# Inverse roots of all norms by a power and one Newton step on GpSimd

**Profile.** One profiled execution on the slowest core, in us unless ns is written; L12 is line 12 of the kernel. 1 busy time (PEld: TensorE's weight loads), 2 busy tenths in 40 slices (PEclk: granted clock), 3 DMA queues, 4 the chain that ended last, 5 costly groups with the idle time before them and its releaser, 6 DMA issues. The chain is left out here.

```text
span 1579.7 us, 32733 instructions
## 1 busy us (share of the span) xinstructions
PE 1201.6 (76%) x11892; PEld 831.8 (53%) x11892; DVE 1161.8 (74%) x2338; ACT 671.2 (42%) x1532; POOL 566.8 (36%) x759
## 2 busy tenths in 40 slices
PE   2786659999998765538999993888888328999991
PEld 1453424444443533327988881444444228888881
DVE  7656766777772578777888774999899576788774
ACT  1452115666667365525555551111111124565550
POOL 6313410000000266413444442565657412544440
PEclk9997889999999887859999996999999658999996
DMA  4001840343300144312111113101110011111115
GB/s 148 1 1 40 132 109 10 52 56 47 42 2 1 58 134 137 104 54 65 47 40 45 41 41 117 41 27 37 31 34 14 16 59 47 44 43 43 43 41 170
DMA packets 63555, 87.58 MB, mean 55 GB/s; under 512 B 10658, under 2 KB 43490, under 8 KB 63330
## 3 DMA queue, kind: packets, MB, share of 16 engines
q1 hardware_dynamic: 53794, 63.77, 16.2%
q0 software_dynamic: 7488, 20.46, 4.1%
q10 hardware_dynamic: 2176, 2.10, 0.4%
HBM read 63.29 MB, written 22.81 MB: 55 GB/s over the span
## 5 line engine op out<-in xcount | busy, mean ns | idle before, releaser
L1432 ACT ACTIVATE ex_gelu<-ps,ex_biases 128x128 f32<-128x128 f32 x624 | 178.4, 369 | 202.5 <-PE ps L1389 202.5
L838 DVE TENSOR_REDUCE at_max_pieces<-ps 128x1 f32<-128x512 f32 (+3 forms) x384 | 189.9, 550 | 65.6 <-PE ps L686 50.3
L1389 PE MATMUL ps<-ex_gelu_parts,ex_weights 128*128 128x128 f16 x3744 | 223.2, 220 | 0.0
L820 ACT ACTIVATE expert_weights<-ps 128x512 f32<-128x512 f32 (+3 forms) x384 | 173.1, 491 | 114.1 <-PE ps L699 75.6
L1389 PEld LDWEIGHTS ps<-ex_gelu_parts,ex_weights 128*128 128x128 f16 x3744 | 213.5, 98 | 0.0
L1467 DVE COPY ex_weights<-expert_weights 128x2048 f16 (+1 forms) x234 | 199.8, 881 | 0.7 <-issue 0.7
L1365 POOL DMA_INDIRECT moe_out<-ex_out,slot_outputs x78 | 88.9, 1140 | 238.1 <-DVE ex_out L1502 238.1
L1359 POOL DMA_INDIRECT ex_rows<-moe_rows,slot_tokens x78 | 129.9, 1665 | 96.7 <-POOLq L1054 59.7
L150 POOL TENSOR_TENSOR newton<-rstd 128x4 f32<-128x4 f32 x36 | 10.5, 293 | 385.9 <-DVE rstd L144 383.9
L683 PE MATMUL ps<-expert_weights 96*128 96x512 bf16 (+3 forms) x384 | 117.9, 337 | 23.3 <-DVE at_max_pieces L838 16.0
L1389 PE MATMUL ps<-ex_yT,ex_weights 128*128 128x128 f16 x1872 | 121.2, 223 | 15.9 <-DVE ex_yT L1477 15.5
(11 more groups left out here) (249 smaller groups left out, 2198.6 us busy)
## 6 DMA issues: line engine op xcount, KB each, us to landing
ew_raw<-in_L_ffn_W SPq DMA_DIRECT2D x32, 512.0 KB, 3.7
expert_weights<-qk_parts SPq DMA_DIRECT2D x96, 128.0 KB, 6.8
qk_parts<-pr_parts SPq DMA_DIRECT2D x16, 384.0 KB, 2.5
moe_rows<-rt_rows SPq DMA_DIRECT2D x8, 512.0 KB, 3.0
re_expert_rows<-moe_out SPq DMA_DIRECT2D x16, 256.0 KB, 2.7
re_rotation<-in_c_rotation SPq DMA_DIRECT2D x16, 256.0 KB, 2.6
co_rows<-moe_out SPq DMA_DIRECT2D x16, 256.0 KB, 4.8
w_natural<-in_L_ffn_w SPq DMA_DIRECT2D x2, 1024.0 KB, 7.8
```

The lines of the kernel that those rows point to most:

```text
L820: nc.scalar.activation(E[:, (s * NU + u) % 2, hh, j * P:GW], ps[:, SB + n % NSB, j * P:GW], ACT.Exp, scale=HD ** -0.5).then_inc(ex.sem, 1)
L838: nc.vector.tensor_reduce(mx[:, s % 2, hh * BT + i, bk:bk + 1], ps[:, max_bank(c), 0:width(pieces[n])], AX.X, ALU.max).then_inc(mxd.sem, 1)
L1389: last = pe.matmul(bank[:, mo * P:(mo + 1) * P], w[:, pw, k, mo * P:(mo + 1) * P], act[:, pa, k, :], start=(k == 0 and n == 0), stop=(k == ...
L1432: last = nc.scalar.activation(g32[:, n, c, :], bank[:, c * P:(c + 1) * P], ACT.Gelu, bias=bb[:, par, n, c:c + 1], scale=scale)
```

**Timings so far.**

- measured time, median of 3 runs: 1579.6 us (1579.08 to 1581.08)
- span of the profiled execution: 1579.7 us
- TensorE matmul, busy: 1201.6 us (76%)
- VectorE, busy: 1161.8 us (74%)
- ScalarE, busy: 671.2 us (42%)
- GpSimd, busy: 566.8 us (36%)
- mean granted TensorE clock: 0.900
- retention stage, about 960 to 1240 us: TensorE 216.0, VectorE 242.1, GpSimd 168.1 us busy

**Computes.**

```python
def _layernorm(x, axis=-1, eps=1e-05):
    m = jnp.mean(x, axis=axis, keepdims=True)
    v = jnp.var(x, axis=axis, keepdims=True)
    return (x - m) / jnp.sqrt(v + eps)
...
    # inside _L1_attn_ref (retention, 16 heads of 16 channels)
    mu = jnp.mean(yg, axis=-1, keepdims=True)
    var = jnp.var(yg, axis=-1, keepdims=True)
    yn = (yg - mu) / jnp.sqrt(var + EPS)
    yn = yn.reshape(B * T, C) * gn_weight[None] + gn_bias[None]
...
    x = x + 0.5 * _L0_ffn_ref(_layernorm(x), ...)    # dense, 1024 hidden
    x = x + _L0_attn_ref(_layernorm(x), ...)         # causal attention, 16 heads
    x = x + 0.5 * _L0_ffn_ref(_layernorm(x), ...)
    x = x + 0.5 * _L1_ffn_ref(_layernorm(x), ...)    # 8 experts, top 2
    x = x + _L1_attn_ref(_layernorm(x), ...)         # retention with decay
    x = x + 0.5 * _L1_ffn_ref(_layernorm(x), ...)
```

**Modification.** The guess from the bits of the number is gone from VectorE. GpSimd takes the variance to the power -0.5 with an instruction of two tensors, the second being a small tensor filled with -0.5 at the start, and refines the result by one Newton step in place of three. The instruction on VectorE that writes the variance now signals GpSimd itself.

```diff
@@ layer_norm_steps: aggregate @@
         link(ins)
-
-        v, r = m.var[:, 0:n], m.rstd[:, 0:n]
-        link(nc.vector.tensor_scalar(v, m.mv[:, 0:n, 1], EPS, 1.0 / (scale * scale), ALU.add, ALU.mult))
-        return guess_root(nc, link, v, r)
+        return nc.vector.tensor_scalar(m.var[:, 0:n], m.mv[:, 0:n, 1], EPS, 1.0 / (scale * scale), ALU.add, ALU.mult)
...
-def guess_root(nc, link, v, r):
-
-    link(nc.vector.tensor_scalar(r.bitcast(I32), v.bitcast(I32), 1, None, ALU.arith_shift_right))
-    return nc.vector.tensor_scalar(r.bitcast(I32), r.bitcast(I32), -1.0, float(0x5f3759df), ALU.mult, ALU.add)
-
-
-def refine_root(nc, link, v, r, t):
-
-    for step in range(3):
-        link(nc.gpsimd.tensor_tensor(t, r, r, ALU.mult))
-        link(nc.gpsimd.tensor_tensor(t, t, v, ALU.mult))
-        link(nc.gpsimd.tensor_scalar(t, t, -0.5, 1.5, ALU.mult, ALU.add))
-        ins = nc.gpsimd.tensor_tensor(r, r, t, ALU.mult)
-        if step < 2:
-            link(ins)
-    return ins
+def refine_root(nc, link, v, r, t, power):
+
+    link(nc.gpsimd.tensor_tensor(r, v, power[:, 0:v.shape[1]], ALU.pow))
+    link(nc.gpsimd.tensor_tensor(t, r, r, ALU.mult))
+    link(nc.gpsimd.tensor_tensor(t, t, v, ALU.mult))
+    link(nc.gpsimd.tensor_scalar(t, t, -0.5, 1.5, ALU.mult, ALU.add))
+    return nc.gpsimd.tensor_tensor(r, r, t, ALU.mult)
...
@@ quantize_phase, gpsimd @@
+            nc.gpsimd.memset(m.power[:], -0.5).then_inc(cleared.sem, 1)
+            pool.wait_ge(cleared.sem, 1)
...
@@ routing_phase, vector @@
-                link(v.tensor_scalar(var_[:, first:end], mv[:, first:end, 1], EPS, 1.0 / (YS * YS), ALU.add, ALU.mult))
-                guess_root(nc, link, var_[:, first:end], rstd_[:, first:end]).then_inc(var.sem, 1)
+                v.tensor_scalar(var_[:, first:end], mv[:, first:end, 1], EPS, 1.0 / (YS * YS), ALU.add, ALU.mult).then_inc(var.sem, 1)
...
@@ retention_phase, vector @@
-                    if last is not None:
+                    if last is not None and step == 4:
+                        last.then_inc(g["guessed"].sem, 1)
+                    elif last is not None:
                         link(last)
-                if i + 1 < N or 0 <= o < N:
-                    guess_root(nc, link, roots[:, 0, rooted(i)], roots[:, 1, rooted(i)]).then_inc(g["guessed"].sem, 1)
...
@@ macaron @@
+        m.power = sb("root_power", [P, 1 + NH], F32)
```

More of the change, by code:

```diff
@@ L212, in _ @@
         def _(pool):
+            nc.gpsimd.memset(m.power[:], -0.5).then_inc(cleared.sem, 1)
+            pool.wait_ge(cleared.sem, 1)
             nc.gpsimd.memset(m.over.Kp[QK:QK + PARTS], 1.0).then_inc(cleared.sem, 1)
-            pool.wait_ge(cleared.sem, 1)
+            pool.wait_ge(cleared.sem, 2)
             nc.gpsimd.memset(m.over.V[:, :, :, HD:HP], 0.0).then_inc(cleared.sem, 1)
-            pool.wait_ge(cleared.sem, 2)
+            pool.wait_ge(cleared.sem, 3)
             nc.gpsimd.memset(m.over.V[:, :, :, HD:HD + 1], 1.0).then_inc(cleared.sem, 1)
             pool.wait_ge(var.sem, 1)
-            refine_root(nc, linker(pool, pchain), m.var[:, 0:GT], m.rstd[:, 0:GT], m.nt[:, 0:GT]).then_inc(rstd.sem, 1)
+            refine_root(nc, linker(pool, pchain), m.var[:, 0:GT], m.rstd[:, 0:GT], m.nt[:, 0:GT], m.power).then_inc(rstd.sem, 1)
         @block.scalar
@@ L342, in root @@
                 pool.wait_ge(var.sem, var.at(g + 1))
-                refine_root(nc, link, m.var[:, 0:GT], m.rstd[:, 0:GT], m.nt[:, 0:GT]).then_inc(rstd.sem, 1)
+                refine_root(nc, link, m.var[:, 0:GT], m.rstd[:, 0:GT], m.nt[:, 0:GT], m.power).then_inc(rstd.sem, 1)
             def bias(g):
@@ L1290, in _ @@
                 pool.wait_ge(var.sem, var.at(n + 1))
-                refine_root(nc, link, var_[:, first:end], rstd_[:, first:end], work[:, first:end]).then_inc(rstd.sem, 1)
+                refine_root(nc, link, var_[:, first:end], rstd_[:, first:end], work[:, first:end], m.power).then_inc(rstd.sem, 1)
             for g in range(1, NG, 2):
@@ L1848, in _ @@
                 last = norm_step(0, step, alone=True)
-                if last is not None:
+                if step == 4:
+                    last.then_inc(g["guessed"].sem, 1)
+                elif last is not None:
                     link(last)
-            guess_root(nc, link, roots[:, 0, 0:1], roots[:, 1, 0:1]).then_inc(g["guessed"].sem, 1)
             norm_end(0)
@@ L1933, in _ @@
             pool.wait_ge(g["guessed"].sem, 1)
-            refine_root(nc, link, *(roots[:, n, 0:1] for n in range(3))).then_inc(g["rooted"].sem, 1)
+            refine_root(nc, link, *(roots[:, n, 0:1] for n in range(3)), m.power).then_inc(g["rooted"].sem, 1)
             pool.wait_ge(g["loaded"].sem, 16 * NLOAD)
@@ L1939, in _ @@
                     pool.wait_ge(g["guessed"].sem, i + 2)
-                    refine_root(nc, link, *(roots[:, n, rooted(i)] for n in range(3))).then_inc(g["rooted"].sem, 1)
+                    refine_root(nc, link, *(roots[:, n, rooted(i)] for n in range(3)), m.power).then_inc(g["rooted"].sem, 1)
                     pool.wait_ge(g["rooted"].sem, i + 2)
```

**Estimate beforehand.** The prediction took roots on GpSimd to hold up VectorE, and TensorE behind it. Savings of 5 (projection), 4 (feed-forward), 8 (retention) and 1 us (routing) made -18, less 4 for overlap: 1566 us, range 1554 to 1578.

**Effect.** Run time went down by 1.0%.

The changed kernel takes 1561.9 us (1561.5 to 1562.3) against 1579.3 us before: the ratio is 0.9895, 95% interval 0.9879 to 0.9911. It is 17.5 us faster. The profiled executions span 1560.3 and 1579.7 us.

What follows compares the result with a forecast made beforehand.

Steps and rivals of the forecast that it cites:

- a shorter root on GpSimd would shorten the kernel: In all roots: one power replaces two Newton steps (2.57 us) and the guess; a root ends 1.4 to 2.0 us earlier.
- The power was put at 0.6 to 1.2 us: GpSimd's new power instruction: likely duration 0.6 to 1.2 us, with no profile row giving one.
- A power of 6 us, the forecast's case for a slower kernel: Slow power on GpSimd at 17 columns: kernel about 1630 us; slower by over 0.2% given chance 0.13.
- Retention was to give 8 us: Retention steps: about 0.4 us in each of some 14, 1.5 us in each of the last two; 8 us saved.
- The feed-forward was to give 4 us: Feed-forward stages: of VectorE's 15.1 us of waits, TensorE and later elementwise work give some back; 4 us saved.
- The 5 us for the projection: q/k projection: most of VectorE's 6.4 us of waits before the normalised tile goes; 5 us saved with the guesses.
- 4 us were taken off for GpSimd's work moved earlier: GpSimd's long elementwise work, moved earlier, overlaps and slows other VectorE work; 4 us off the gain.
- The forecast of -14 us: Whole kernel: the stage savings sum to -18 us, less 4 us for GpSimd's overlap, giving 1565.6 us.
- Routing gave 1.8 us in place of 1: Routing stage: forecast to save 1 us.

**Why the total came close while several of its terms did not.**

**The main cause.** The gain of 17.5 us comes from the twelve roots of four columns in the two feed-forward stages and around the projection. VectorE works in order, so while it waits for a root it also holds back the elementwise pieces that TensorE and ScalarE need next. In one root of the first feed-forward, the time from the variance to the finished root fell from 4.88 to 2.37 us. The waits for these roots fell from 21.5 to 6.7 us in all. The stages with these roots take 19.1 us less in the profiled executions, which are 19.4 us apart. With the new root in these places alone the kernel took 1559.0 us against 1580.9 us; with it in retention alone it took 1581.7 us against 1581.7.

**That a shorter root on GpSimd would shorten the kernel: right.** With one more Newton step behind the power in these twelve places, the time rose from 1559.0 to 1568.2 us, and VectorE's waits for them from 6.8 to 15.7 us. With the guess computed on VectorE all the same, it rose to 1567.8 us. So the chain carries a part of 9.2 us at least, and the guess costs time too, though only 2.9 us of its 8.8 show in the profile where these roots are. The two leave 3.9 of the 21.9 us; with one more Newton step the chain was still 0.66 us shorter than the old one (3.57 against 4.23 us), and neither run puts that back.

**The power was put at 0.6 to 1.2 us: wrong for the seventeen columns it was meant for.** There it took 3.07 us; with four columns it took 1.10 us, so the number held there by luck. The estimate was one for all widths, taken from no row; the neighbouring product of 17 columns (0.22 us) said nothing of a power. A power of 6 us, the forecast's case for a slower kernel, did not come, but half of it was enough to leave retention without a gain.

**Retention was to give 8 us, 0.4 us in each of 14 steps and 1.5 in each of two (8.6 when added up): this step failed.** It gave nothing (283.6 us before, 284.5 after). First, at 17 columns the power takes what it replaces: the root ends 4.34 us after the variances are ready, and before it ended 4.32 us after the guess's start. Second, a shorter root did not help by itself at the one length that was run. With the guess and one Newton step (two left out) the kernel took 1566.5 us, 7.5 us more than with three steps. Its root ended 1.60 us after the variances, where the forecast comes to about 2.0 to 2.6; one of just that length was not run. The idle 0.36 us ahead of the norm, which stood in about two of three steps, was indeed saved, but the sum of the rotated queries and keys, now beside GpSimd's work, took 1.05 us instead of 0.69, the cast of the normalised tile 1.87 instead of 0.77, and a steady step 17.07 us instead of 15.98.

**The feed-forward was to give 4 us: mis-sized.** Its two stages take 14.5 us less (104.8 to 97.3 and 120.8 to 113.8). The forecast counted VectorE's 15.1 us of waits there as mostly paid back elsewhere. They were not: 10.6 us of waits went, and eight guesses of about 0.4 us are another 3.2, together 13.8, close to the 14.5 measured. That VectorE was itself on the path here is read from this sum. The 5 us for the projection held: 5.2 us, from the weights' turning to the end of attention (10.1 to 7.9 and 386.5 to 383.5).

**4 us were taken off for GpSimd's work moved earlier: not spent in retention.** In the change as made, the root there ends as late as before, so nothing moved. The effect itself is real: it is what made the short root in retention slower. When, with that short root, GpSimd's products waited until VectorE had written both halves of the normalised tile (the cast and the low half), the cast took 0.29 us, a step 14.50 us instead of 17.07, and the kernel 1535.6 us. A part of this came by TensorE: its gap ahead of the matmuls for the attention scores fell from 1.26 to 0.43 us, its clock in a steady step rose from 0.90 to 1.00, and VectorE's 1.38 us of waits for them went.

So that 1566 us came close to 1561.9 is in good part luck. The forecast of -14 us had 8.9 us too much from retention; against that stand 10.5 us too little from the feed-forward and the 4 us taken off. Routing gave 1.8 us in place of 1, and the experts, which no term named, took 1.3 us more.

The Trainium skill, "SBUF — State Buffer", section "Who interferes with whom", says that VectorE and GpSimd share one pair of ports, that a cast in a 2-port mode needs it, and that the later of the two then waits for the other's whole instruction. The trace agrees: with GpSimd's product begun 0.23 us ahead, the cast of 0.29 us took 1.87 us and ended 0.16 us after the product. By the same section a VectorE instruction with two SBUF inputs contends with GpSimd's reads; here the low half, with two such inputs, took 0.43 us when GpSimd was idle and 0.89 us beside GpSimd's scaling of the head norm. One row differs: beside GpSimd's power of 3.07 us, which reads two such inputs as well, the sum of rotated queries and keys, also with two, took the 0.69 us that it took before.

**What to carry to other kernels.**

Before replacing several small instructions by one of another kind, look at the width of each place where it stands: this power paid at 4 columns (1.10 us against two Newton steps and a guess) and broke even at 17 (3.07 us). A wait of an in-order engine that also serves the critical matmuls can count in full, as in the feed-forward stages here; sum it, and add the instructions that leave that engine (10.6 and 3.2 us against 14.5 measured). When an engine's result is made ready earlier, see what it does next: a shorter root in retention made the kernel 7.5 us slower, and the same root with GpSimd's large product placed behind VectorE's short casts took it from 1566.5 to 1535.6 us.

**What was not expected of the hardware.**

- A power of two tensors on GpSimd took 0.56, 1.10, 2.27, 2.90 and 3.07 us for 1, 4, 12, 16 and 17 columns of 128 partitions: about 0.16 us for each column ((3.07 - 0.56) / 16). A product of 17 columns took 0.22 us.
- While such a power of 3.07 us ran, VectorE's instructions beside it kept their usual times: the sum of rotated queries and keys took 0.69 us, as before the change, but 1.05 us beside GpSimd's products of 256 columns.
- A cast of 128x256 on VectorE took 0.29, 0.77 or 1.87 us, by what GpSimd was doing.
